# Four-layer graph network on one core: ScalarE, VectorE and GpSimd issue the work of an attention cycle in another order

## The diff under test

The lists of ScalarE, VectorE and GpSimd for one cycle of both attention phases are reordered, differently in layer 0 and layer 3. In layer 0 ScalarE now takes the transposed probabilities and the transposed input before the exponentials that stood between them, and the second graph's exponentials come last. In layer 3 one of three groups of these exponentials stays ahead of the copies. VectorE's cycle is split into two halves, with the absolute maximum ahead of the maximum for graph 0 of layer 0, and one half of k copied earlier in layer 3. No operation, size or buffer changes, and TensorE's order stays.

```diff
--- before.py
+++ after.py
@@ -823,40 +823,48 @@
                 NT = [spot(k, FIRST_T + j) for j in range(PARTS)]
                 if ahead:
                     copy_q(k + 2, parity, 0)
-                if is_first:
-                    high_o(k, 0)
-                if nxt:
-                    exps(k + 1, 0, 0)
-                if ahead:
+                if not is_first and ahead:
                     copy_q(k + 2, parity, 1)
                 copy_probsT(1, 0, ST[0])
                 copy_probsT(1, 1, ST[1])
-                if nxt:
-                    exps(k + 1, 0, 1)
+                if is_first:
+                    if ahead:
+                        copy_q(k + 2, parity, 1)
+                    high_o(k, 0)
+                    if h:
+                        norm.act_rstd(act, k + 3)
                 copy_probsT(1, 2, ST[2])
                 if is_first:
                     copy_factors(1, ST[C])
+                elif h:
+                    norm.act_rstd(act, k + 3)
+                if nxt:
+                    exps(k + 1, 0, 0)
+                    exps(k + 1, 0, 1)
+                if is_first and ahead:
+                    copy_k(k + 2, parity, 0)
                 if nxt:
                     exps(k + 1, 0, 2)
-                if h:
-                    norm.act_rstd(act, k + 3)
-                if ahead and is_first:
-                    copy_k(k + 2, parity, 0)
                 if is_first:
+                    if ahead:
+                        copy_k(k + 2, parity, 1)
                     high_o(k, 1)
-                if ahead and is_first:
-                    copy_k(k + 2, parity, 1)
+                elif nxt:
+                    exps(k + 1, 1, 0)
                 if nxt:
-                    exps(k + 1, 1, 0)
                     copy_probsT(0, 0, NT[0])
                     copy_probsT(0, 1, NT[1])
-                    exps(k + 1, 1, 1)
+                if is_first and nxt:
+                    copy_probsT(0, 2, NT[2])
                 if h:
                     high_h(k + 3)
+                if is_first and nxt:
+                    copy_factors(0, NT[C])
+                    exps(k + 1, 1, 0)
+                elif nxt:
+                    copy_probsT(0, 2, NT[2])
                 if nxt:
-                    copy_probsT(0, 2, NT[2])
-                    if is_first:
-                        copy_factors(0, NT[C])
+                    exps(k + 1, 1, 1)
                     exps(k + 1, 1, 2)
 
             cycle(0, 0, True, True, True)
@@ -898,16 +906,23 @@
                 nc.vector.tensor_tensor(s[:, g], S, b[:, None, None, :].to_broadcast([P, R, C, P]), ALU.add
                                         ).then_inc(s_taken.sem, 1)
 
-            def shift_scores(k, g):
+            def max_scores(k, g):
                 dve.wait_ge(s_taken.sem, at(s_taken, k, g + 1))
                 nc.vector.tensor_reduce(s_max[:, g], s[:, g], AX.X, ALU.max).then_inc(max_ready.sem, 1)
+
+            def negate_max(k, g):
                 dve.wait_ge(max_ready.sem, at(max_ready, k, g + 1))
                 nc.vector.tensor_scalar(s_shift[:, g], s_max[:, g], -1.0, None, ALU.mult
                                         ).then_inc(shift_ready.sem, 1)
 
+            def shift_scores(k, g):
+                max_scores(k, g)
+                negate_max(k, g)
+
             def abs_scores(k, g):
 
                 if is_first:
+                    dve.wait_ge(s_taken.sem, at(s_taken, k, g + 1))
                     nc.vector.tensor_reduce(s_abs[:, g].rearrange("p c r -> p r c"), s[:, g], AX.X, ALU.max, apply_absolute_value=True
                                             ).then_inc(abs_ready.sem, 1)
 
@@ -927,6 +942,9 @@
                     dve.wait_ge(back_free[slot].sem, back_free[slot].base + n + 1)
                 dve.wait_ge(probs_ready.sem, at(probs_ready, k, (g + 1) * C))
                 nc.vector.reciprocal(rsum[:, g], s_sum[:, g]).then_inc(rsum_ready.sem, 1)
+
+            def spread_factors(k, g):
+
                 if is_first:
                     dve.wait_ge(rsum_ready.sem, at(rsum_ready, k, g + 1))
                     dve.wait_ge(abs_ready.sem, at(abs_ready, k, g + 1))
@@ -992,41 +1010,72 @@
                 copy_k(1, 1, 1)
             take_values(1, 1, 1)
             invert_sums(0, 0)
+            spread_factors(0, 0)
             low_h(2)
             abs_scores(0, 1)
 
+            def first_graph(k, parity, ahead, h, nxt, first, before):
+                if h and is_first:
+                    norm.dve_moments(dve, k + 3, 1 - parity)
+                if nxt:
+                    take_scores(k + 1, 1 - parity, 0)
+                if not first:
+                    take_result(k - 1, 1, spot(k - 1, SECOND_OUT))
+                if is_first:
+                    invert_sums(k, 1)
+                    take_o(k, 0, before)
+                    spread_factors(k, 1)
+                    if nxt:
+                        abs_scores(k + 1, 0)
+                        shift_scores(k + 1, 0)
+                else:
+                    if h:
+                        norm.dve_moments(dve, k + 3, 1 - parity)
+                    if nxt:
+                        max_scores(k + 1, 0)
+                    invert_sums(k, 1)
+                    if nxt:
+                        negate_max(k + 1, 0)
+                    take_o(k, 0, before)
+                if ahead:
+                    take_values(k + 2, parity, 0)
+
+            def second_graph(k, parity, ahead, h, nxt):
+                place = spot(k, SECOND_T + C)
+                if nxt:
+                    take_scores(k + 1, 1 - parity, 1)
+                    max_scores(k + 1, 1)
+                if is_first:
+                    take_o(k, 1, place)
+                    take_result(k, 0, spot(k, FIRST_OUT))
+                    if nxt:
+                        invert_sums(k + 1, 0)
+                        spread_factors(k + 1, 0)
+                    if ahead:
+                        take_values(k + 2, parity, 1)
+                    if nxt:
+                        negate_max(k + 1, 1)
+                        abs_scores(k + 1, 1)
+                else:
+                    if ahead:
+                        copy_k(k + 2, parity, 0)
+                    if nxt:
+                        negate_max(k + 1, 1)
+                    take_result(k, 0, spot(k, FIRST_OUT))
+                    if ahead:
+                        copy_k(k + 2, parity, 1)
+                    take_o(k, 1, place)
+                    if ahead:
+                        take_values(k + 2, parity, 1)
+                    if nxt:
+                        invert_sums(k + 1, 0)
+                if h:
+                    low_h(k + 3)
+
             def cycle(k, parity, ahead, h, nxt, first):
                 before = first_spot(C) if first and is_first else spot(k - 1, FIRST_T + C)
-                if not first:
-                    take_result(k - 1, 1, spot(k - 1, SECOND_OUT))
-                if nxt:
-                    take_scores(k + 1, 1 - parity, 0)
-                    shift_scores(k + 1, 0)
-                take_o(k, 0, before)
-                invert_sums(k, 1)
-                if h:
-                    norm.dve_moments(dve, k + 3, 1 - parity)
-                if nxt:
-                    abs_scores(k + 1, 0)
-                if ahead:
-                    take_values(k + 2, parity, 0)
-                if nxt:
-                    take_scores(k + 1, 1 - parity, 1)
-                    shift_scores(k + 1, 1)
-                take_result(k, 0, spot(k, FIRST_OUT))
-                if ahead and not is_first:
-                    copy_k(k + 2, parity, 0)
-                take_o(k, 1, spot(k, SECOND_T + C))
-                if nxt:
-                    invert_sums(k + 1, 0)
-                if ahead and not is_first:
-                    copy_k(k + 2, parity, 1)
-                if nxt:
-                    abs_scores(k + 1, 1)
-                if ahead:
-                    take_values(k + 2, parity, 1)
-                if h:
-                    low_h(k + 3)
+                first_graph(k, parity, ahead, h, nxt, first, before)
+                second_graph(k, parity, ahead, h, nxt)
 
             cycle(0, 0, True, True, True, True)
             for k, parity in cycles(dve, 1, NP - 4):
@@ -1038,15 +1087,14 @@
 
         @block.gpsimd
         def _(pool):
-            def add_bo(k, parity):
-
-                x.wait_loaded(pool, k, parity)
-                for g in range(G):
-
-                    slot, n = spot(k - 1, (FIRST_OUT, SECOND_OUT)[g])
-                    pool.wait_ge(back_free[slot].sem, back_free[slot].base + n + 1)
-                    nc.gpsimd.tensor_tensor(xb[:, g, :], x.graph(k, g), bo[:, :],
-                                            ALU.add).then_inc(xb_ready.sem, 1)
+            def add_bo(k, parity, g):
+
+                if g == 0:
+                    x.wait_loaded(pool, k, parity)
+                slot, n = spot(k - 1, (FIRST_OUT, SECOND_OUT)[g])
```

(9 more changed lines are left out.)

## The computation

```python
def L0(x, adj):                      # layer 0
    q, k, v = heads(x @ Wq.T), heads(x @ Wk.T), heads(x @ Wv.T + bv)
    scores = einsum('bhqd,bhkd->bhqk', q, k) * 384 ** -0.5 + (adj + adj)[:, None]
    nonzero = any(scores != 0, axis=-1, keepdims=True)
    p = nan_to_num(softmax(where(nonzero, scores, -inf)))
    return merge(einsum('bhqk,bhkd->bqhd', p, v)) @ Wo.T + bo

def L3(x, adj):                      # layer 3
    q, k, v = heads(x @ Wq + bq), heads(x @ Wk + bk), heads(x @ Wv + bv)
    scores = einsum('bhqd,bhkd->bhqk', q, k) / sqrt(32) + beta * adj[:, None]
    p = softmax(where(adj[:, None] > 0, scores, -9e15))
    return merge(einsum('bhqk,bhkd->bhqd', p, v))

for L in (L0, L1, L2, L3):           # L1, L2: graph layers, not touched
    x = x + L(relu(layernorm(x)), adj)
```

## Baseline

| | |
|---|---|
| measured, three runs | 3485.07 us median |
| the profiled execution | 3481.25 us, span 3479.5 us |
| TensorE busy in the span | 3146.0 us, 90% |
| VectorE / ScalarE / GpSimd busy | 70% / 47% / 31% |
| mean granted TensorE clock | 0.978 |
| one exponential of 128x128 (L766) and reading its sum | 397 ns and 196 ns |
| one copy of transposed probabilities (L773) | 590 ns |
| adding the bias to the scores (L898), their maximum (L903) | 1755 ns, 1753 ns |
| layer 0: two successive starts of L898 for graph 0 | 427.93 and 452.55 us |
| layer 3: two successive starts of L886 for the last chunk | 3099.87 and 3120.24 us |

### Its profile

How to read it: one execution, slowest core, us unless ns; L and a number is a source line. 1 busy time by engine, 2 the same in 40 slices (tenths; PEclk the granted TensorE clock), 3 DMA queues, 4 the chain that set the end, 5 groups by cost and what they waited for, 6 DMA issues and landing times. The chain is left out here.

```text
span 3479.5 us, 77984 instructions
## 1 busy us (share of the span) xinstructions
PE 3146.0 (90%) x25664; PEld 2876.5 (83%) x25664; DVE 2444.9 (70%) x5042; ACT 1645.5 (47%) x5686; POOL 1062.6 (31%) x1103
## 2 busy tenths in 40 slices
PE   7888888885999999999996999999999978888887
PEld 6777777775888888888886999999999867788776
DVE  6676776765777788777775666666766667676765
ACT  5666666664322223333223333333333247777776
POOL 3323232322233433333332222222222223333332
PEclk9999999997999999999998999999999999999998
DMA  3111111101111110111102111111111111111110
GB/s 113 38 36 38 36 38 36 34 30 56 59 36 36 36 36 29 33 35 36 36 28 63 41 51 50 50 45 45 45 45 45 41 38 43 48 47 42 43 48 29
DMA packets 145229, 149.19 MB, mean 43 GB/s; under 512 B 9744, under 2 KB 142736, under 8 KB 145168
## 3 DMA queue, kind: packets, MB, share of 16 engines
q1 hardware_dynamic: 145168, 148.42, 13.8%
HBM read 98.05 MB, written 50.33 MB: 43 GB/s over the span
## 5 line engine op out<-in xcount | busy, mean ns | idle before, releaser
L766 ACT ACTIVATE l_probs<-l_s,l_s_shift 128x128 f32<-128x128 f32 x1536 | 596.2, 397 | 75.6 <-DVE l_s_shift L905 75.6
L766 ACT ACTIVATION_READ_ACCUMULATOR l_probs<-l_s,l_s_shift 128x1 f32 x1536 | 301.4, 196 | 0.0
L898 DVE TENSOR_TENSOR l_s<-l_SO,l_bias 128x1536 f32<-128x1536 f32 x128 | 224.6, 1755 | 74.5 <-PE l_SO L601 74.5
L773 ACT ACTIVATE l_probsT<-l_back 128x512 f32<-128x512 f32 x384 | 213.5, 590 | 70.8 <-PE l_back L610 67.7
L348 POOL TENSOR_TENSOR l_xhat<-x,l_in_moments 128x384 f32<-128x384 f32 x128 | 104.2, 836 | 452.4 <-ACT l_in_rstd L340 446.6
L1586 POOL TENSOR_SCALAR l_second_t<-l_second_t 128x768 f32<-128x768 f32 x62 | 173.6, 2800 | 218.9 <-DVE l_second_t L1546 218.9
L610 PE MATMUL l_back<-ident,l_probs 128*128 128x128 f32 x1536 | 218.1, 279 | 23.1 <-ACT l_probsT L773 21.6
L903 DVE TENSOR_REDUCE l_s_max<-l_s 128x12 f32<-128x1536 f32 x128 | 224.4, 1753 | 4.4
L111 PE MATMUL l_front<-l_hT_hi,l_wq_hi 128*128 128x256 f32 x576 | 178.3, 310 | 43.1 <-DVE l_hT_lo L877 43.0
L610 PEld LDWEIGHTS l_back<-ident,l_probs 128*128 128x128 f32 x1536 | 176.5, 142 | 45.7 <-ACT l_probsT L773 25.5
L1388 ACT ACTIVATE l_second_hs<-l_second_ring,l_second_diag_r 128x384 f32<-128x384 f32 x64 | 37.2, 581 | 369.3 <-PE l_second_ring L113 369.3
(11 more groups left out here) (280 smaller groups left out, 10909.1 us busy)
## 6 DMA issues: line engine op xcount, KB each, us to landing
x_mid<-x SPq DMA_DIRECT2D x96, 384.0 KB, 2.5
x<-x_mid SPq DMA_DIRECT2D x96, 384.0 KB, 3.4
x<-in_x SPq DMA_DIRECT2D x32, 384.0 KB, 3.2
out<-x SPq DMA_DIRECT2D x32, 384.0 KB, 2.5
l_adj<-in_adj SPq DMA_DIRECT2D x64, 128.0 KB, 2.9
l_first_adj<-in_adj SPq DMA_DIRECT2D x64, 128.0 KB, 2.4
l_second_adj<-in_adj SPq DMA_DIRECT2D x64, 128.0 KB, 2.1
l_first_adjT<-in_adjT SPq DMA_DIRECT2D x32, 128.0 KB, 2.5
```

The lines of the kernel that those rows point to most:

```text
L766: ins = nc.scalar.activation(probs[:, g, r, c, :], s[:, g, r, c, :], ACT.Exp, bias=s_shift[:, g, r, c:c + 1], accum_out=s_sum[:, g, c, r:r ...
L773: nc.scalar.activation(probsT[:, g, c].rearrange("p r k -> p (r k)"), back[slot][:, :], ACT.Copy).then_inc(back_free[slot].sem, 1)
L898: nc.vector.tensor_tensor(s[:, g], S, b[:, None, None, :].to_broadcast([P, R, C, P]), ALU.add).then_inc(s_taken.sem, 1)
```

## Expected

TensorE was taken to set the pace, idle only for late releases of PSUM buffers or operands. Of about 160 us of removable waits, three quarters, 120 us, were counted, giving 3365 us, range 3335 to 3420.

## On the chip

The kernel now needs 5.3% less time.

The kernel after takes 3296.82 us (median of four runs, 3294.24 to 3299.45) against 3483.22 us for the kernel before: 186.4 us less, a ratio of 0.9467 with a 95% interval of 0.9450 to 0.9483.

The account below looks back on a forecast made before the run.

Parts of the forecast that it names:

- What bounds the layers: Layers 0 and 3: TensorE sets the pace and idles only for late releases, 3.2 and 2.0 us per cycle.
- The price, a later shift and later exponentials: Graph 0's shift comes later, in layer 0 behind 1.75 us of absolute maximum; graph 1's layer 0 exponentials enter the next cycle.
- I take about three quarters, since removed waits partly come back: Both layers: of about 160 us of waits, 120 us go, since removed waits partly return at the next release.
- the prediction's own layout of the cycle: Laid out by durations, shift and exponentials end before TensorE wants them, with one to two us to spare.
- The ceiling of 160 us: Listed TensorE waits that can go: 93.6 + 60.0 = 153.6 us in two windows, about 160 us over both phases.

## Review

### Why the prediction was right in direction and wrong in size

The main cause of the gain is ScalarE's order. A kernel in which ScalarE's list alone was new took 3333.4 us against 3485.3, 151.8 us less; the change as a whole takes 3296.8, 186.4 us less. The copies that free TensorE's buffers, and the high part that TensorE's next projection needs, stood behind exponentials that nothing waited for yet.

- **What bounds the layers: right.** The prediction said that TensorE stands still only for late releases, most of all 2.18 us ahead of the output projection of the second graph. With four exponentials alone put behind those copies, this wait became 0.67 us and the kernel took 3382.4 us; with the whole change it is 0.45 us.
- **The price, a later shift and later exponentials: right.** It was said that both end before TensorE wants them, with one to two us to spare. In the kernel after, in the cycle of layer 0 from 404 to 425 us, the last exponential of each graph ends 1.4 us before the first of that graph's probabilities is transposed, and the only wait left in a cycle of layer 0 is those 0.45 us. It holds only together with ScalarE's order, though: with VectorE's and GpSimd's new lists and ScalarE's old one, the later shift held up the copies and the kernel took 3735.8 us. How much the two lists depend on each other was not in the prediction.
- **"I take about three quarters, since removed waits partly come back": this step failed.** The prediction listed about 160 us of waits over both layers and counted on 120. Over the whole of layer 0 the waits for the copies fell from 82.6 + 18.2 = 100.8 us to 13.5 + 1.4 = 14.9 us, and in layer 3 the waits for the low part and for k from 39.4 + 22.4 = 61.8 us to about 2 us (the rows of before stand below). Some 146 of 163 us of listed waits are gone for good: nine tenths, not three quarters. No row stood behind the discount, and the prediction's own layout of the cycle, with one to two us to spare, spoke against it.
- **The ceiling of 160 us was itself too low: also wrong.** The two layers lost 108.0 + 77.5 = 185.5 us, more than all waits listed for them. Two terms were missing.
  - *TensorE's clock.* In layer 0 of the kernel before, the granted clock was 0.50 for 3.4 us in nearly every third cycle, about 1 us after the end of the 2.18 us wait. An undisturbed cycle is 24.6 us, but three cycles with one such drop are 75.1 us, 25.03 in the mean: 0.4 us per cycle, about 13 us in layer 0. The sum had no term for the clock, though a mean of 0.97 stood in the row from which the busy times were taken. With four exponentials alone put behind the copies, the clock is 1.00 from 200 to 600 us. There the waits for the copies in layer 0 became shorter but not fewer (96 against 91), and still TensorE was busy for 694.7 in place of 711.1 us up to the start of layer 1, with the same instructions. That is 16 us for the clock, the beginning and the end of the layer included.
  - *The end of a matmul beside each wait.* In a stream the matmuls overlap; ahead of a wait nothing overlaps the last one, and its end counts as busy. In the rows of the kernel before below, a matmul lasts 0.28 us while its successor starts 0.11 us later, so each wait hides another 0.17 us behind "busy". With 57 waits fewer in layer 0 (91 against 34) and 56 fewer in layer 3 (59 against 3), that makes about 9.5 us in each. This is an estimate from those rows, and two kernels bear it out in layer 3, where the clock is 1.00 from 2900 to 3300 us in each of them. With the four exponentials moved alone, 29 waits for the low part went (40.1 to 0.6 us) and TensorE's busy time fell by 4.0 us, 0.14 us per wait. With the copy of k put earlier on top of ScalarE's new list, 30 waits for it went (19.4 to 1.3 us) and the busy time fell by 6.1 us, 0.20 us per wait.
- **The sum, once more.** Waits about 146, clock 16, ends of matmuls 19, together 181 of the 185.5 us that the two layers lost. The last two terms are busy time: TensorE's fell by 26.8 us in layer 0 and 14.3 in layer 3. Some 4 us are not assigned, most of them in layer 3. In the last 30 us of that layer the granted clock is 0.64 to 0.68 before and 0.78 to 0.83 after, which may hold them; no run isolated it.

TensorE's waits in the kernel before, from 30 to 833.5 us (layer 0) and then from 2845 to 3479 us (layer 3):

```profile
PE l_back L111 <- ACT l_probsT L773: 82.6, 62, 2.2
PE l_back L610 <- ACT l_probsT L773: 18.2, 29, 2.5
```

```profile
PE l_front L111 <- DVE l_hT_lo L877: 39.4, 29, 1.5
PE l_front L111 <- DVE l_kT L886: 22.4, 30, 0.8
```

The timeline of the kernel before, matmuls of a stream, and then a row of windows that holds such a drop of the clock:

```profile
428.54 0.28 PE L112 MATMUL l_front<-l_hT_lo,l_wq_hi 128*128 128x256 f32 x1
428.65 0.28 PE L113 MATMUL l_front<-l_hT_hi,l_wq_lo 128*128 128x256 f32 x1
```

```profile
423.80:425.00 1.20, 1.18 (x7) 1.20 (x8) 0.17 (x1) 1.20 (x7) 0.00 (x0) 0.96 0.00 0
425.00:428.00 3.00, 3.00 (x29) 2.34 (x28) 0.63 (x2) 0.58 (x4) 0.84 (x1) 0.50 0.00 0
```

The Trainium skill says in TensorE: Matmul & The Clock Gate, Step-by-step: what each phase is for, that the end of one matmul overlaps the beginning of the next, so that one alone costs more than one in a stream. The 0.28 us of duration beside 0.11 us of spacing agree.

What the single parts are worth: ScalarE's list alone brings 152 us (3333.4 us); on top of it the copy of k ahead of the negation and the result in layer 3 another 23 us (3310.3 us); GpSimd's list brings nothing that can be measured (3297.1 us with its old list and the other two new). The 10 us that VectorE's list adds in layer 0 go with the wait for the values' copy, 8.2 us in 31 times over that layer with ScalarE's list alone and absent after; no run isolated that.

### What to carry to other kernels

In an in-order engine that serves both urgent and deferrable work, put what frees the bottleneck's buffers ahead of what nobody waits for yet: moving four exponentials per cycle behind the copies that followed them brought 102.8 us of 3485 by itself. Order the lists of different engines together: with ScalarE's old list, VectorE's and GpSimd's new ones cost 250 us; with its new list, VectorE's adds 37 us to the 152 that ScalarE's brings alone. And price a wait of TensorE by the length of the whole cycle, over several cycles: the listed idle time leaves out the end of the matmul before it and whatever the clock takes back after it.

### What the runs showed of the hardware

TensorE's clock fell in the middle of steady work. In layer 0 of the kernel before TensorE stood for 2.18 us in each cycle of 25 us, and in nearly every third cycle the granted clock then was 0.50, which is 1.2 GHz, for 3.4 us, from about 1 us after the end of the wait; the 24 score matmuls took 1.67 us in such a stretch and 0.95 outside. With the wait at 0.67 us, and in the middle of layer 3 of the kernel before, with waits of 1.2 and 0.8 us in a cycle of 20 us, the clock stayed at 1.00. With waits of 3.5, 2.3 and 1.7 us in a cycle of 32 us it fell to 0.87 on average. The Trainium skill says in TensorE: Matmul & The Clock Gate, What's actually happening, that 1.2 GHz is the default and activity releases the clock to 2.4 GHz. The two levels agree with the rows. Why one wait of 2.18 us is followed by a drop and the next two are not was not tried.
